# Buffers for keys and values halved, one addition moved to GpSimd, and the work beside the projections reordered

## What was changed

Four buffers for the high and low parts of values and keys (`kv_sb`) become two, so that each is written four times rather than twice, and the writer waits for the store of what was in it. The addition `pos + neg` that begins `select` leaves VectorE and becomes GpSimd's part of `update`. The order of the query weights and of what is done beside the first query group changes; the first load of the raw output weight moves from the second query group of sequence 0 into `output_weight(0)`, and `output_weight` now stands ahead of `rows` and `flush` in the lists. The bias `bk` shares a semaphore with the other small loads. In the second phase two of the first query loads and one load of the output weight are issued at other steps.

```diff
-Q_FIRST = (0, 1, 5, 6, 7, 4, 3, 2)
+Q_FIRST = (0, 1, 3, 4, 5, 6, 7, 2)
...
-    out += [("values", KC - 1), ("values_out",)] + up(0, 6, *split("Q", 5)) + up(0, 7, *split("Q", 6))
-
-    beside = {0: {0: split("Q", 7), 1: rows(0, 6) + split("Q", 4), 2: [("turn", 0), ("turn", 1)], 3: rows(0, 7) + [("turn", 2), ("turn", 3)],
-                  4: split("Q", 3), 5: [("mask",), ("route", 1)] + split("Q", 2)}}
+    out += [("values", KC - 1), ("values_out",)] + split("Q", 3) + up(0, 6, *split("Q", 4)) + up(0, 7, *split("Q", 5))
+
+    beside = {0: {1: rows(0, 6) + split("Q", 6), 2: [("turn", 0)] + split("Q", 7), 3: rows(0, 7) + [("turn", 1)],
+                  4: [("turn", 2), ("turn", 3)], 5: [("mask",), ("route", 1)], 6: split("Q", 2)}}
     for i in range(1, NB):
-        beside[i] = {n: rows(i, 6 + n) if n < 2 else [] for n in range(KC)}
+        beside[i] = {n: [("output_weight", KC * (i - 1) + n)] if i < NB - 1 else [] for n in range(KC)}
+        beside[i][0] += rows(i, 6)
+        beside[i][1] += rows(i, 7)
         if i < NB - 1:
-            for n in range(KC):
-                beside[i][n] += [("output_weight", KC * (i - 1) + n)]
             beside[i][2] += [("route", i + 1)]
...
             if k == 0 and i == 0:
-                out += [("expand", 1, 1), ("output_weight_in",)]
+                out += [("expand", 1, 1)]
...
-        kv_sb = [at(f"kv_sb{k}", [P, 2, HALF], (AT_W_HI, AT_W_LO)[k % 2] + (2 + k // 2) * 4096, F32R) for k in range(4)]
+        kv_sb = [at(f"kv_sb{k}", [P, 2, HALF], (AT_W_HI, AT_W_LO)[k] + 2 * 4096, F32R) for k in range(2)]
...
@@ SyncE
-            def output_weight_in():
-                sp.wait_ge(stage_lo, len(SEQ))
-                load_raw(0)
-                load_raw(1)
-
             def output_weight(n):
+                if n == 0:
+                    sp.wait_ge(stage_lo, len(SEQ))
+                    load_raw(0)
+                    load_raw(1)
                 sp.wait_ge(wolo_done, n + 1)
...
-                for n in range(4):
-                    load_q(n)
+                load_q(0)
+                load_q(1)
...
-                if live(s + 1, CHUNKS) and s >= 3:
+                if live(s + 1, CHUNKS) and s >= 1:
                     load_q(s + 1)
...
-                if s == 6:
+                if s == 3:
                     sp.wait_ge(hn_copied, ALL)
                     sp.wait_ge(hlo_done, ALL)
                     load_output_weight(1)
...
@@ VectorE
             def keys_out():
-                dve.wait_ge(bk_in, 16)
+                dve.wait_ge(small_in, 80)
...
             def select(i, c):
                 m = KC * i + c
-                dve.wait_ge(sign_step, 2 * m + 2)
-                wait(dve, hn_mm, m - 2)
-                wait(dve, hhi_done, m - 2)
-                dve.tensor_tensor(h_t[m % 3][:], pos[m % 2][:], neg[m % 2][:], ALU.add).then_inc(sign_ready, 1)
                 dve.wait_ge(f_ready, m + 1)
                 dve.wait_ge(sign_ready, m + 1)
                 dve.copy_predicated(h_t[m % 3][:], finite[m % 2][:], x_sb[:, c, :]).then_inc(h_ready, 1)
...
@@ ScalarE
             def turn(r):
                 act.wait_ge(turn_mm, r + 1)
-                act.wait_ge(kv_stored[r], 32)
-                act.activation(kv_sb[r][:, 0, :], ps_turn, ACT.Copy).then_inc(kvhi_done, 1)
+                act.wait_ge(kv_stored[r % 2], 64 + 64 * (r // 2))
+                act.activation(kv_sb[r % 2][:, 0, :], ps_turn, ACT.Copy).then_inc(kvhi_done, 1)
 
             def values_out():
                 act.wait_ge(v_mm, KC)
                 for g in range(4):
-                    act.activation(kv_sb[g][:, 0, :], ps_q[g], ACT.Copy).then_inc(kvhi_done, 1)
+                    wait(act, kv_stored[g % 2], 32 * (g // 2))
+                    act.activation(kv_sb[g % 2][:, 0, :], ps_q[g], ACT.Copy).then_inc(kvhi_done, 1)
...
@@ GpSimd
+            def signs(m):
+                pool.wait_ge(sign_step, 2 * m + 2)
+                wait(pool, hn_mm, m - 2)
+                wait(pool, hlo_done, m - 2)
+                pool.tensor_tensor(h_t[m % 3][:], pos[m % 2][:], neg[m % 2][:], ALU.add).then_inc(sign_ready, 1)
+
+            def update(i, c):
+                signs(KC * i + c)
```

More of the change, by code:

```diff
@@ L285, in xattn_kernel @@
         ident_set, ident_ready, warm_set = sem("ident_set"), sem("ident_ready"), sem("warm_set")
-        small_in, bk_in, router_in, x_in = sem("small_in"), sem("bk_in"), sem("router_in"), sem("x_in")
+        small_in, router_in, x_in = sem("small_in"), sem("router_in"), sem("x_in")
         ctx_in = [sem(f"ctx_in{k}") for k in range(3)]
@@ L292, in xattn_kernel @@
         kvhi_done, kvlo_done = sem("kvhi_done"), sem("kvlo_done")
-        kv_stored = [sem(f"kv_stored{k}") for k in range(4)]
+        kv_stored = [sem(f"kv_stored{k}") for k in range(2)]
         al_mm, route, route_exp = sem("al_mm"), sem("route"), sem("route_exp")
@@ L358, in small @@
                 if i == 0:
-                    sp.dma_start(bk_b[:], bk.unsqueeze(0).to_broadcast([P, H])).then_inc(bk_in, 16)
                     for dst, src in ((bq_c, bq), (bv_c, bv)):
@@ L362, in small @@
                     sp.dma_start(mask_i[:], mask.rearrange("b v -> (b v)").unsqueeze(0).to_broadcast([P, NB * V])).then_inc(small_in, 16)
+                    sp.dma_start(bk_b[:], bk.unsqueeze(0).to_broadcast([P, H])).then_inc(small_in, 16)
                     sp.dma_start(bo_b[:], bo.unsqueeze(0).to_broadcast([P, H])).then_inc(small_in, 16)
@@ L372, in turn @@
                 for l in range(2):
-                    rows = kv_sb[r][:, l, :].bitcast(F32).rearrange("p (c b v) -> p c b v", c=KC // 2, b=2)
+                    rows = kv_sb[r % 2][:, l, :].bitcast(F32).rearrange("p (c b v) -> p c b v", c=KC // 2, b=2)
                     for b in range(2):
-                        sp.dma_start(k_d[l, 2 * t + b, :, 4 * half:4 * half + 4, :], rows[:, :, b, :]).then_inc(kv_stored[r], 16)
+                        sp.dma_start(k_d[l, 2 * t + b, :, 4 * half:4 * half + 4, :], rows[:, :, b, :]).then_inc(kv_stored[r % 2], 16)
             def values_out():
@@ L382, in values_out @@
                         sp.dma_start(v_d[l, t * P:(t + 1) * P, half * HALF:(half + 1) * HALF],
-                                     kv_sb[g][:, l, :].bitcast(F32)).then_inc(kv_stored[g], 16)
+                                     kv_sb[g % 2][:, l, :].bitcast(F32)).then_inc(kv_stored[g % 2], 16)
             def store_h(m):
@@ L461, in zero @@
             def zero():
-                for k in range(4):
-                    sp.wait_ge(kv_stored[k], 96)
+                for k in range(2):
+                    sp.wait_ge(kv_stored[k], 192)
                 sp.wait_ge(sign_ready, ALL)
                 sp.wait_ge(h_ready, ALL)
-                for n in range(4):
-                    load_q(n)
+                load_q(0)
+                load_q(1)
                 sp.wait_ge(zeroed, 2)
@@ L528, in _ @@
             run({"split": split, "turn": turn, "values_out": values_out, "route": small, "update": update, "select": select,
-                 "flush": flush, "query_out": query_out, "pair_out": pair_out, "output_weight_in": output_weight_in,
-                 "output_weight": output_weight, "zero": zero, "step": step})
+                 "flush": flush, "query_out": query_out, "pair_out": pair_out, "output_weight": output_weight, "zero": zero, "step": step})
             for k in range(4):
@@ L756, in turn @@
                 dve.wait_ge(kvhi_done, 4 + r + 1)
-                dve.tensor_tensor(kv_sb[r][:, 1, :], ps_turn, kv_sb[r][:, 0, :], ALU.subtract).then_inc(kvlo_done, 1)
+                dve.tensor_tensor(kv_sb[r % 2][:, 1, :], ps_turn, kv_sb[r % 2][:, 0, :], ALU.subtract).then_inc(kvlo_done, 1)
             def values_out():
@@ L761, in values_out @@
                     dve.wait_ge(kvhi_done, g + 1)
-                    dve.tensor_tensor(kv_sb[g][:, 1, :], ps_q[g], kv_sb[g][:, 0, :], ALU.subtract).then_inc(kvlo_done, 1)
+                    dve.tensor_tensor(kv_sb[g % 2][:, 1, :], ps_q[g], kv_sb[g % 2][:, 0, :], ALU.subtract).then_inc(kvlo_done, 1)
             def mask_addend():
                 flat = mask_f[:].rearrange("p b v -> p (b v)")
-                dve.wait_ge(small_in, 64)
+                dve.wait_ge(small_in, 80)
                 dve.tensor_scalar(flat, mask_i[:], 0.0, None, ALU.not_equal).then_inc(mask_step, 1)
@@ L810, in copy_h_rows @@
                 c = m % KC
-                if m == 0:
-                    dve.wait_ge(small_in, 64)
                 dve.wait_ge(hn_mm, m + 1)
@@ L988, in split @@
                     act.wait_ge(k_copied, 4)
[L989 to L992, removed]
+                if what == "Q" and k == 2:
+                    for j in range(2):
+                        act.wait_ge(kv_stored[j], 192)
+                if what == "Q" and k >= 3:
                     act.wait_ge(v_mm, KC)
@@ L1034, in query_out @@
                 if i == 0 and g == 0:
-                    act.wait_ge(small_in, 64)
```

(3 more changed lines are left out.)

## The program it belongs to

```python
logits = einsum('bsh,nh->bsn', x, router_W) + router_b          # 8 experts
w = softmax(logits)
a_sum = einsum('bsh,arh->bsr', x, lora_A)                       # lora_A: 4 x 64 x 1024
y = einsum('bsr,nhr->bsnh', a_sum, lora_B)
out = x + 0.5 * einsum('bsn,bsnh->bsh', w, y)
h = nan_to_num(out, nan=0.0, posinf=1e4, neginf=-1e4)

Q = h @ Wq.T + bq;  K = ctx @ Wk.T + bk;  V = ctx @ Wv.T + bv
attn = softmax(where(mask != 0, Q K^T / sqrt(32), -inf))
o = h + (attn @ V) @ Wo.T + bo
result = layernorm(o) * ln_g + ln_b
```

## Baseline

| | before |
|---|---|
| time, median of 3 (lowest to highest) | 699.82 us (699.19 to 699.91) |
| profiled execution: time, span | 699.19 us, 697.4 us |
| PE / PEld / DVE / ACT / POOL busy, share of the span | 96% / 82% / 71% / 42% / 30% |
| PE busy in 80 to 120 us; granted clock there | 32.62 of 40 us; 0.91 |
| PE busy in 300 to 350 us; granted clock there, and in 350 to 400 us | 45.71 of 50 us; 1.00, 0.93 |
| PE busy in 400 to 600 us | 200.00 of 200 us |
| PE's waits: L622 (`rows`) for DVE's hn_sb L815 | 8.4 us in 4 waits, longest 4.3 us |
| PE's waits: L576 (`turn`) for DVE's kv_sb L757 | 4.4 us in 2 waits, longest 2.9 us |
| POOL, L1127, 128x512 from 128x512, mean of 64 | 1045 ns |
| DVE, L839 (pos + neg, 128x512), at 81.70 us | 0.68 us |
| POOL memset L1122, 128x2048, at 339.26 us | 1.81 us |

### Its profile

The page is one execution under the profiler, slowest core; times in us unless marked ns, Lnnn a source line. Parts: engine busy times, 40 slices in busy tenths (PEclk is TensorE's granted clock), DMA queues, the critical chain, the costliest instruction groups (busy, mean ns, idle before and its releaser), DMA issues.

```text
span 697.4 us, 10734 instructions
## 1 busy us (share of the span) xinstructions
PE 669.2 (96%) x3615; PEld 573.4 (82%) x3615; DVE 498.4 (71%) x948; ACT 295.4 (42%) x891; POOL 208.9 (30%) x215
## 2 busy tenths in 40 slices
PE   8999889999999999999798999999999999999995
PEld 6878667788788888888677898888888888888884
DVE  5779882567835785577835777888888888888734
ACT  4622321302122122310215675766666666666511
POOL 0300000200020000200403333456665566656652
PEclk9999989999999999999999999999999999999999
DMA  9965675313776347651346797353545244523211
GB/s 310 316 228 166 194 229 137 150 48 90 241 246 237 92 146 247 213 180 46 150 126 180 251 414 246 77 173 93 162 111 163 76 144 119 167 87 110 105 69 69
DMA packets 101062, 115.18 MB, mean 165 GB/s; under 512 B 41360, under 2 KB 75280, under 8 KB 101008
## 3 DMA queue, kind: packets, MB, share of 16 engines
q1 hardware_dynamic: 101008, 114.50, 50.4%
HBM read 68.33 MB, written 46.14 MB: 164 GB/s over the span
## 4 chain that ended last, share of the span: by engine, by line
PE 83%; DVE 10%; issue 2%; ACT 2%; SPq 2%; DMA 1%; POOL 0%; DVEq 0%; ACTq 0%
PE ps L539 24%; PE ps L541 24%; PE ps L540 24%; PE ps L681 4%; PE ps L590 3%; PE ps L622 2%; DVE w_lo L745 1%; DVE q_sb L852 1%; DMA stage<-WkT 1%; DVE h_t L839 1%; DVE x_sb L826 1%; PE ps L602 1%; DVE pos L831 1%; DVE h_t L842 1%; SPq L346 1%
## 5 line engine op out<-in xcount | busy, mean ns | idle before, releaser
L539 PE MATMUL ps<-act_hi,w_hi 128*128 128x512 f32 x256 | 103.9, 406 | 3.6 <-DVE q_sb L852 2.2
L539 PE MATMUL ps<-wo_hi,cx_hi 128*128 128x512 f32 x256 | 104.5, 408 | 0.0
L1053 ACT ACTIVATE s_sb<-s_sb,s_min 128x64 f32<-128x64 f32 x256 | 86.3, 338 | 42.3 <-DVE s_min L878 42.3
L540 PE MATMUL ps<-act_lo,w_hi 128*128 128x512 f32 x256 | 101.6, 397 | 0.0
L541 PE MATMUL ps<-act_hi,w_lo 128*128 128x512 f32 x256 | 101.5, 396 | 0.0
L541 PE MATMUL ps<-wo_hi,cx_lo 128*128 128x512 f32 x256 | 100.2, 392 | 0.0
L1116 POOL TENSOR_TENSOR u_sb<-a_sb,w_sb 128x512 f32<-128x512 f32 x16 | 21.9, 1392 | 261.5 <-DVE w_sb L796 256.2
L540 PE MATMUL ps<-wo_lo,cx_hi 128*128 128x512 f32 x256 | 100.2, 391 | 0.0
L1025 ACT ACTIVATE act_hi<-h_t 128x512 fp32r<-128x512 f32 x32 | 20.2, 633 | 164.9 <-DVE h_t L842 164.9
L1134 POOL TENSOR_TENSOR s_sb<-s_sb,s_min 128x256 f32<-128x256 f32 x64 | 39.3, 614 | 147.3 <-DVE s_min L878 147.3
L873 DVE SCALAR_TENSOR_TENSOR s_sb<-ps,mask_f 128x512 f32<-128x512 f32 x64 | 44.2, 691 | 51.8 <-PE ps L541 50.0
(11 more groups left out here) (110 smaller groups left out, 1521.1 us busy)
## 6 DMA issues: line engine op xcount, KB each, us to landing
q_cols<-q_sb SPq DMA_DIRECT2D x32, 512.0 KB, 4.5
qb<-q_cols SPq DMA_DIRECT2D x64, 256.0 KB, 3.5
x_sb<-xT SPq DMA_DIRECT2D x32, 256.0 KB, 3.0
h_rows<-hn_sb SPq DMA_DIRECT2D x32, 256.0 KB, 3.0
output_weights<-wo_sb SPq DMA_DIRECT2D x32, 256.0 KB, 2.8
z_sb<-h_rows SPq DMA_DIRECT2D x16, 512.0 KB, 4.1
out<-z_sb SPq DMA_DIRECT2D x15, 512.0 KB, 2.9
stage<-WkT SPq DMA_DIRECT2D x8, 512.0 KB, 6.3
```

What stands on the lines that cost most here:

```text
L539: pe.matmul(dst, lh, rh, start=(first and j == 0), stop=False)
L540: pe.matmul(dst, lh, rl, start=False, stop=False)
L1053: act.activation(s_sb[c % 4][:, h, :], s_sb[c % 4][:, h, :], ACT.Exp, bias=s_min[c % 2][:, h:h + 1], scale=-1.0, accum_out=s_sum[c % 2][:, ...
```

## Timing with the edit

Slower: a run takes 1.3% more time than it did.

| | before | after |
|---|---|---|
| time, median of 4 (lowest to highest) | 699.66 us (699.19 to 699.91) | 708.69 us (708.0 to 709.73) |
| ratio, 95% interval | | 1.0131, 1.0113 to 1.0148 |
| profiled execution: time, span | 699.19 us, 697.4 us | 709.77 us, 708.0 us |
| PE / DVE / POOL busy | 669.2 / 498.4 / 208.9 us | 671.1 / 472.5 / 256.7 us |
| PE busy in 400 to 600 us | 200.00 us | 200.00 us |

The kernel became 1.3% slower. TensorE's work is the same; VectorE has 25.9 us less of it, and the time did not follow. One execution of the kernel with the early load, further down, took 3196.12 us and is left out of its median and ratio. The ratios of the experiments are against the kernel before in the same session, where single executions of it took 697.51 to 704.19 us, so a microsecond or two between two traces shows little by itself.

The account below looks back on a forecast made before the run. The prediction took TensorE to bound the kernel, so the change acts only where TensorE waits for VectorE. It summed 699.8 + 2 + 9.5 - 5.5 = 706 us, range 700 to 712 us.

Parts of the forecast that it names:

- The first boundary: Near 187 us: rows' copy stands behind the late-loaded output weight; TensorE stalls about 6 us, clock costs about 1.5 us.
- The second boundary: Near 265 us: output weight loaded in time but still first, and the addition slower on GpSimd; 2 us lost.
- The first update and the values: Two buffers and the earlier weight split add about 5 us wait; one-by-one key turns give back 2.9 us; net 2 lost.
- The last boundary: Near 343 us: GpSimd's memset no longer beside the comparisons, most of a 4.3 us wait and lowered clock go; 5.5 gained.
- The way to a faster kernel: Whole memset gain, key turns win 3 us, late load unseen but for 3 us: 697 us; faster by over 0.2% 0.11.
- the three terms: First update and values 2 us lost, first two boundaries together 9.5 us lost, last boundary 5.5 us gained.

Follow-up runs that it names:

- the kernel with the early load: The changed kernel with the first two raw output weight loads put back into the second query group of sequence 0: 705.62 us, ratio 1.0094.
- Two other kernels with an unchanged first stretch: The changed kernel with rows put back ahead of the output weight (702.02 us), and the changed kernel with the first output weight loaded early again (705.62 us).

## Looking back

### Why the prediction was right, and where its terms were off

The main cause is the output weight: its first load is issued only when the update of sequence 1 has ended, and VectorE must write its low part before it copies the rows that TensorE waits for. Made alone in the kernel before, this gave 709.3 us (1.0141 of before, 1.0115 to 1.0168), as much as the whole change with its 708.69 us (1.0131). With only the order of rows and weight put back, the changed kernel took 702.02 us (1.0032, 1.0014 to 1.0049). The rest of the change loses 5.25 us in the first update and gains 4.37 us at the last boundary, which nearly cancels. The prediction named this step and gave it the largest term. It forecast 706 us, in a range of 700 to 712.

- **The first boundary, near 187 us: a stall of 6 us and 1.5 us of lowered clock.** Right in mechanism, with luck in the sizes. TensorE's wait went from 0.26 to 6.37 us, and the stretch grew by 8.10 us. The forecast made its 6 us of the load, the high part, the low part and the copy. With the late load and the order alone in the kernel before, the wait was 4.92 us, 4.7 us more: there ScalarE took the weight up 2.9 us after the issue (187.54 to 190.41 us), where the forecast counted 3.9 us to landing. In the changed kernel 1.25 us of the 6.37 are GpSimd's additions (5.12 us of wait with the addition back on VectorE), which the forecast did not count at this place, and 2.85 us are the late load (3.52 us of wait with the early load). The lowered clock, 1.2 GHz from 198 to 203 us, cost 2.79 us and not 1.5, and an earlier wait of 0.81 us fell away.
- **The second boundary: 2 us.** The size was right, 1.62 us, the reason only in part. The prediction counted the slower addition in. With the addition back on VectorE the wait was 1.63 us, not shorter than 1.47, and with the late load and the order alone in the kernel before it was 1.63 us too, so it comes from the output weight ahead of the rows. With the rows first this wait was gone, yet the stretch stayed 1.46 us longer than before, as TensorE now waited 1.61 us for the copy of the queries.
- **The first update and the values: 2 us lost.** This is the term that was mis-sized: 5.25 us. Its part from the buffers and the weight split, a wait that grows by about 5 us, was right: with the addition on VectorE the wait was 8.07 us against 3.02 before. With four buffers for the values it fell from 10.88 to 7.09 us, and turning the keys one at a time did remove a wait of 2.86 us. The lowered clock was not given back: the granted clock in 80 to 120 us went from 0.91 to 0.83, and to 0.87 with the addition on VectorE. Missing above all was the addition. The prediction priced it with GpSimd's 1.05 us of another operation, and only at a boundary; in the first update it runs beside VectorE's weight split and took 2.21 us, so that a block took 6.35 us instead of 5.94. With the addition on VectorE, the router's product of sequence 1 started 3.55 us earlier (119.22 instead of 122.77 us), which leaves 1.70 us for buffers and order together, near the 2 us of the forecast. Two other kernels with an unchanged first stretch had it at 121.74 and 121.32 us, so that in the changed kernel the addition's share lies between 2.1 and 3.6 us. Moved alone in the kernel before, it cost 5.23 us there: the shares do not add up, and a split of the 5.25 us is rough.
- **The last boundary: 5.5 us gained.** Right in mechanism, too large in size: 4.37 us. The memset no longer ran beside the comparisons, the 4.3 us wait was gone, and it came back (4.29 us) when the addition went back to VectorE, where this stretch was 5.88 us longer than after the change. With the addition moved alone, the stretch gained 4.68 us. Two new waits for query loads, 1.96 and 0.80 us, took some of the gain back. Their issue now stands behind the loads of the keys, but with the same order of issue and the addition on VectorE only 0.25 us of such a wait was left. No run changed the order of these loads alone, so their share is not settled.

The forecast of 706 us was 2.7 us low. In the two profiled executions the three terms came out 4.6 us higher than forecast: 3.25 us for the first update, 0.2 for the two boundaries, 1.1 for the last one. The medians show less of it, as the profiled execution of the change was 1.1 us above its median. The way to a faster kernel that the prediction named, 697 us, needed the late load to make TensorE wait for 3 us only, and the turns of the keys to win 3 us; the wait was 6.37 us, and the first update lost 5.25 us.

The two engines slow each other here. GpSimd's addition starts 0.16 us behind VectorE's `w_lo`, which reads two tiles in SBUF and keeps its 1.22 us, and takes 2.21 us in place of 1.28. It ends 1.15 us after `w_lo`, as if it had stood still for most of it. The Trainium skill, page "SBUF — State Buffer", section "Who interferes with whom", says that a VectorE instruction with two SBUF inputs contends with a GpSimd instruction that reads SBUF, not with one that only writes it. This trace agrees, and on the second half too: beside the memset the comparisons (one input) took 2.11 instead of 0.42 us, while in the kernel before VectorE's two-input `act_lo` at 340.00 us, beside the memset of 339.26 us, kept 0.69 us. The same section counts `tensor_scalar`, which the comparisons are, among the operations that can take the shared port pair.

### What to carry to other kernels

When a list of stages is walked in order by every engine, look at what the stage ahead of a needed copy waits for: a stage that TensorE does not need, with a load issued only then, held back a copy whose data was ready by 4.7 us here, and this step alone cost 1.4% of the time. Work moved off a busy engine is worth something only where that engine is what TensorE waits for, and is to be priced by its duration beside what will run with it: with the addition alone moved, VectorE was busy 26.3 us less and the time was 0.9989 of before (0.9968 to 1.001), and an addition of 0.68 us became 2.21 us. Its place in the new engine's order can matter more than its duration: here it held back a memset, and the last stretch gained 4.7 us when the addition alone was moved.

### What the runs showed of the hardware that was not expected

- GpSimd's addition of two 128x512 float32 tiles takes 1.28 us, and 2.21 us when it starts just behind VectorE's subtraction of two 128x1024 tiles in SBUF; the subtraction is not slowed.
- GpSimd's memsets of 128x2048 take 1.81 us, and 2.07 to 2.09 us beside VectorE's comparisons, which go from 0.42 to 2.11 us: one of each at a time, in step.
- At the same boundary TensorE waited 1.59, 3.52, 4.92, 5.12, 6.33 and 6.37 us in six kernels; the granted clock in 180 to 215 us was 1.00, 0.95, 0.90, 0.95, 0.90 and 0.85. The longer wait mostly had the lower clock, but not in every pair. With the wait of 6.37 us it stood at 0.50 (1.2 GHz) for the 5 us behind it, and TensorE took 6.00 us for work that took 3.21 us at full clock: 2.8 us on top of the 6.1 us of added wait.
